# Reordering score copies and score products against the gated MLP in a layer's software pipeline

### Which function is being tuned?

```
h   = rms(layernorm(x), attn_norm_w)
q, k, v = h @ Wq, h @ Wk, h @ Wv
glog = log_sigmoid(h @ Wgk1 @ Wgk2 + bgk2) / 16
b   = cumsum(glog) within chunks of 64
A   = tril((q * exp(b) * scale) @ (k * exp(-b)).T)      # per head, per chunk
o   = A @ v + (q * exp(b) * scale) @ S                  # S: state carried over the chunks
o   = rms(o, gnorm_w) * silu(h @ Wg)
x2  = o @ Wo + layernorm(x)
n   = rms(x2, mlp_norm_w)
x1  = x + x2 + (silu(n @ W_gate) * (n @ W_up)) @ W_down
out = x1 + six_attention_nodes(layernorm(x1))
```

### What does the change do?

On VectorE, `scale_weights`, the score copies 0 and 1 and the first two `silu_gate` move behind the block that finishes the norm of group f and writes `hh`; among them, `silu_gate` now goes ahead of the score copies. On TensorE, the score products of tiles 2 and 3 move behind the MLP's products of gate and up and ahead of the transposes of h.

```
--- before.py
+++ after.py
@@ -837,17 +837,6 @@
                     dve.wait_ge(A["ss_ok"].sem, A["ss_ok"].at(k))
                     dve.tensor_scalar(ve2, ss, 1.0 / D, RMS_EPS, ALU.mult, ALU.add).then_inc(A["ve2_ok"].sem, 1)
                     newton(dve, ve2, rr2, rt2, k, "r2a", "r2b", "r2c", "rstd2_ok")
-                if isinstance(i, int) and i == 1:
-                    scale_weights()
-                if i is not None:
-                    scores(i, 0)
-                    scores(i, 1)
-                if j is not None:
-                    silu_gate(j, 0)
-                    silu_gate(j, 1)
-                    if f is None and i is None and k is None:
-                        maxes(stages(2)[2], 0)
-                        maxes(stages(2)[2], 1)
                 if f is not None:
                     newton(dve, ve, rr, rt, f, "ra", "rb", "rc", "rstd1_ok")
                     dve.wait_ge(A["rstd1_ok"].sem, A["rstd1_ok"].at(f))
@@ -866,6 +855,17 @@
                 if isinstance(i, int) and i == 0:
                     dve.wait_ge(L["wo_in"], 16)
                     dve.tensor_scalar(wo[:, :], wo[:, :], cols[:, 2:3], 0.5, ALU.mult, ALU.mult)
+                if isinstance(i, int) and i == 1:
+                    scale_weights()
+                if j is not None:
+                    silu_gate(j, 0)
+                    silu_gate(j, 1)
+                    if f is None and i is None and k is None:
+                        maxes(stages(2)[2], 0)
+                        maxes(stages(2)[2], 1)
+                if i is not None:
+                    scores(i, 0)
+                    scores(i, 1)
                 if j is not None:
                     times_up(j, 0)
                     times_up(j, 1)
@@ -1182,10 +1182,6 @@
                         heads_scores(i, t)
                 if k is not None and f is not None or i is not None and k is not None:
                     transpose_n(k)
-                if i is not None:
-                    for t in range(2, TPI):
-                        pe.wait_ge(A["am_ok"], TPI * i + t - 1)
-                        heads_scores(i, t)
                 if j is not None:
                     if f is None and i is None and k is None:
                         scores(stages(2)[2], 0)
@@ -1201,6 +1197,10 @@
                 if k is not None and f is None and i is None:
                     transpose_n(k)
                     project_qk(stages(1)[1])
+                if i is not None:
+                    for t in range(2, TPI):
+                        pe.wait_ge(A["am_ok"], TPI * i + t - 1)
+                        heads_scores(i, t)
                 if f is not None:
                     pe.wait_ge(A["h_ok"], f + 1)
                     if k is not None:
```

### Where does the old version spend its time?

One profiled execution on the slowest core, in us unless ns is written; L12 is line 12 of the kernel. 1 busy time (PEld: TensorE's weight loads), 2 busy tenths in 40 slices (PEclk: granted clock), 3 DMA queues, 4 the chain that ended last, 5 costly groups with the idle time before them and its releaser, 6 DMA issues.

```text
span 1182.8 us, 28000 instructions
## 1 busy us (share of the span) xinstructions
PE 1116.4 (94%) x10236; PEld 778.9 (66%) x10236; DVE 838.9 (71%) x1857; ACT 739.1 (62%) x1597; POOL 428.5 (36%) x848
## 2 busy tenths in 40 slices
PE   5789999977999999999999999999999999999995
PEld 3466555544676677777777777677777777777773
DVE  3556788755677777777777788777777777777783
ACT  4333556642576666666766677666666766666674
POOL 3211111113333333333333378733333333433375
PEclk9688999988899999999999999999999999999999
DMA  8000000005656665666566666765666666566640
GB/s 220 1 1 1 1 0 0 0 1 80 83 84 92 89 93 83 94 94 88 88 95 92 84 92 103 108 91 83 96 94 86 87 98 90 84 96 93 85 69 24
DMA packets 83549, 87.02 MB, mean 74 GB/s; under 512 B 11482, under 2 KB 69342, under 8 KB 83422
## 3 DMA queue, kind: packets, MB, share of 16 engines
q1 hardware_dynamic: 82254, 83.17, 48.5%
q0 software_dynamic: 848, 2.11, 1.1%
q10 hardware_dynamic: 320, 0.05, 0.0%
HBM read 6.51 MB, written 2.10 MB: 7 GB/s over the span
## 4 chain that ended last, share of the span: by engine, by line
PE 80%; POOL 6%; DVE 5%; issue 4%; ACT 3%; DMA 1%; SPq 0%; POOLq 0%; ACTq 0%; DVEq 0%
PE bank L1137 72%; PE bank L1446 3%; PE bank L1453 3%; DVE region L933 1%; DVE region L1050 1%; PE bank L1419 1%; POOL out L597 1%; POOL region L422 1%; POOL xall L424 1%; DVE region L967 1%; POOL region L420 1%; POOL hl L539 1%; DMA wa<-in_L_attn_Wg 1%; PE bank L1279 0%; ACT region L739 0%
## 5 line engine op out<-in xcount | busy, mean ns | idle before, releaser
L739 ACT ACTIVATE region<-bank 128x512 f32<-128x512 f32 x768 | 416.9, 595 | 262.7 <-PE bank L1137 250.7
L1050 DVE TENSOR_REDUCE region<-bank 128x2 f32<-128x512 f32 x768 | 491.9, 681 | 79.3 <-PE bank L1137 79.1
L1137 PE MATMUL bank<-st 48*128 48x256 f32 x3072 | 376.5, 352 | 5.2 <-DVE region L1050 5.1
L1137 PEld LDWEIGHTS bank<-st 48*128 48x128 f32 x3072 | 267.0, 190 | 84.5 <-issue 30.6
L1137 PE MATMUL bank<-region 128*32 128x256 f32 (+5 forms) x3586 | 262.2, 379 | 4.7 <-issue 1.5
L539 POOL TENSOR_TENSOR hl<-qk,one_col 128x512 fp32r<-128x512 f32 x96 | 99.8, 1039 | 409.9 <-ACT qk L706 409.9
L1137 PEld LDWEIGHTS bank<-region 128*32 128x32 f32 (+3 forms) x3586 | 131.4, 115 | 95.0 <-issue 24.8
L1137 PE MATMUL bank<-mst,ones 64*128 64x512 bf16 x768 | 151.1, 389 | 0.2 <-ACT region L739 0.2
L542 POOL TENSOR_TENSOR hl<-qk,hl 128x512 fp32r<-128x512 f32 x96 | 122.9, 1280 | 7.5
L1066 DVE COPY mrows<-bank 24x256 bf16<-24x256 bf16 x96 | 26.7, 279 | 98.5 <-PE bank L1419 98.3
L1058 DVE COPY region<-bank 128x512 f32<-128x512 f32 x96 | 64.3, 670 | 2.7 <-PE bank L1137 2.7
(11 more groups left out here) (194 smaller groups left out, 1415.1 us busy)
## 6 DMA issues: line engine op xcount, KB each, us to landing
st<-hl SPq DMA_DIRECT2D x576, 128.0 KB, 4.6
mst<-mrows SPq DMA_DIRECT2D x192, 6.0 KB
out<-xall POOLq DMA_DIRECT2D x15, 128.0 KB, 3.8
xall<-in_L_attn_hidden_states SPq DMA_DIRECT2D x1, 768.0 KB, 6.8
cst<-in_constants SPq DMA_DIRECT2D x1, 514.5 KB, 3.8
xT<-in_L_ffn_Wq SPq DMA_DIRECT2D x1, 384.0 KB
xT<-in_L_ffn_Wk SPq DMA_DIRECT2D x1, 384.0 KB
xT<-in_L_ffn_Wv SPq DMA_DIRECT2D x1, 384.0 KB
```

Source lines behind the costliest of these rows:

```text
L739: act.activation(to, x_bank(x, k, e)[:, :].rearrange("p (j q) -> p j q", j=2), ACT.Exp).then_inc(B["exp_ok"], 1)
L1050: dve.tensor_reduce(mx[s.n % 2][:, to:to + 2], s_bank(s, k, e)[:, :].rearrange("p (j k) -> p j k", j=2), AX_X, ALU.max, negate=True).then_ ...
L1137: return pe.matmul(o, w, x, start=start, stop=stop, skip_group_check=skip)
```

### How fast was the old version?

| | us |
|---|---|
| median of three runs | 1186.14 |
| lowest, highest | 1184.64, 1186.98 |
| the profiled execution, own time | 1184.64 |
| its span in the profile | 1182.8 |
| PE (TensorE) busy | 1116.4 (94%) |
| DVE (VectorE) busy | 838.9 (71%) |
| ACT (ScalarE) busy | 739.1 (62%) |
| POOL (GpSimd) busy | 428.5 (36%) |
| PE share of the chain that ended last | 80% |

### Did it help?

Slower: a run takes 1.1% more time than it did.

The changed kernel takes 1198.43 us (median of 4 runs, 1196.95 to 1199.43), the kernel before 1185.39 us beside it (4 runs). The ratio is 1.0111 with a 95% interval of 1.0089 to 1.0134: the change costs about 13 us, which is 1.1% and clear of the noise. The span in the profile grew from 1182.8 to 1197.7 us, with the same 28000 instructions.

A forecast was written before the change was run, and what follows sets the result against it. The prediction took TensorE's chain from L1262 to L1209 in the first stage's full slots as the bound. Full slots 11.5, plus slot n = 1 1.5, minus slot n = 0 3, gave 10 us more: 1196 us, range 1188 to 1207.

The forecast's parts named there:

- main mechanism: First stage, full slots: GpSimd's multiply and add hold VectorE's h block, first SiLU at 134.55, TensorE idles 2.3 us.
- the full slots: First stage, n = 2 to 6, all of f, i, k and j present: five slots give 11.5 us more.
- slot 1: Slot n = 1, VectorE: the folding of weights waits behind the h block, about 1.5 us more.
- slot 0: Slot n = 0: h block finishes before GpSimd's run, TensorE's 3.96 us wait for L861 mostly vanishes, about 3 us less.
- The length of a slot: Full slot, L1262 to L1209 on TensorE: L1209 starts at about 141.1 instead of 138.81, 2.3 us later.
- a wait of 0.7 us between them: TensorE, full slots: second gate product waits 0.7 us, as two mask copies (1.60 us) precede the product with up.
- the fall of the clock: Whole kernel: new gaps could let the granted clock fall; the range allows for this in part, no separate size.
- The strongest other side: GpSimd doesn't hold the block; 0.9 us idle a slot, 0.84 us wait filled, first slot returns 4 us: 1184 us.

### Why was the prediction right, and which of its terms were off?

The forecast was 1196 us, slower, with a range of 1188 to 1207 us; 1198.43 was measured. Direction, place and main mechanism hold; the terms for the full slots, for slot 1 and for slot 0 had other sizes, and that the total came within 2.5 us of the forecast is in part luck: the full slots cost 17.0 us where 11.5 were forecast, and slots 0 and 1 gave back more than they were to.

**The main cause: TensorE waits for VectorE's h block, which GpSimd holds.** In each of the five full slots TensorE now wants the products with up at once, and for them VectorE's gated SiLU; but VectorE first works through the h block, the small operations that finish the norm and write h, and GpSimd's L527 and L530 run at the same moment. The block took 3.86 us instead of 2.0 (L935 1.00 us and L937 1.20 us instead of 0.17), and TensorE idled 2.61 us ahead of the first product with up. By this sum 1.86 us of the idle time are the hold, and the other 0.75 us are the new order alone. Each step of this had been forecast, the idle time as 2.3 us. The hold by L530 is shown by a run that only shortened that addition: L937 fell to 0.38 us, the idle time to 1.80 us, a full slot by 0.8 us where the clock fell as before, and the kernel to 1191.72 us, while the same cut in the kernel before left its slot at 27.0 us. The hold by L527 (0.83 us) is read from the rows, and the block took 2.0 us when GpSimd was made to wait for it. The Trainium skill, "SBUF — State Buffer", section "Who interferes with whom", states that a VectorE operation with two inputs in SBUF contends with a GpSimd operation that reads SBUF, and that the port pair they share is an exclusive lock. The rows agree: L935 ends at 132.06 us, with L527 at 132.05, and in the kernel before the SiLU L974, with one input in PSUM, took 1.29 us for two beside L530, as it takes 1.28 without it.

**The length of a slot: forecast 2.3 us more, measured 3.3.** Idle time 2.61 us, products 5.33 us instead of 3.87, less the 0.84 us wait that was filled: 2.61 + 1.46 - 0.84 = 3.23 us, and 3.31 between the marks. The forecast had two errors here. It let the h block end 1.1 us behind GpSimd's addition, and it was 1.45 us, because two more small operations stand ahead of the last four. And it took the products at full clock with a wait of 0.7 us between them, 4.58 us. The product behind the wait came as forecast: it loaded its weights 2.58 us after the first started, against 2.64, as the slower first products only filled part of the wait. But from there to the late score products it took 2.75 us where the forecast had 1.94: the granted clock was 0.56 in the 3 us behind the idle time and 0.83 in the 2.4 us after them. What the clock costs is seen where only L530 had been shortened: the slot in which the clock stayed up was 28.5 us, two in which it fell 29.5 and 29.6. The forecast had the fall of the clock only as a reason for the upper end of its range; it happened in every full slot.

**What moving the late score products costs.** The forecast counted a wait of 0.7 us between the products. With TensorE's part of the change alone, in a slot in which the clock stays up, waits of 0.61 and 1.11 us came and 0.84 us went: 1.0 us a slot, 1192.34 us, ratio 1.0037. The rest of the loss, two thirds of it, needs VectorE's part. With VectorE's part alone the kernel took 1217.51 us, since TensorE then waits 3.84 us for the score copies.

**Slot n = 1, forecast 1.5 us, measured 5.3 us and given back.** The folding of weights did wait behind the h block, TensorE idled 1.64 us there, and the clock, 0.56 from 56 to 66 us where it had been 1.00, stretched the rest. The stretch between this slot's L1209 and the next slot's first transposes then was 5.0 us shorter, because from 76 to 86 us the clock was 1.00 instead of 0.53. The sum is 0.2 us. That the lower clock merely changed places is what two profiles show; no run separates it. The place also moves without any change of order on VectorE or TensorE: with only L530 cut in the kernel before, slot 2's first transposes started at 103.55 us instead of 98.60.

**Slot n = 0, forecast 3 us less, measured 3.7.** The h block was all but done when GpSimd's copies began (its last four operations took 1.38 us instead of 1.11 beside them), and L1209 no longer waited 3.96 us. With this one step alone the kernel was 0.17% faster, the interval going from 0.40% faster to 0.05% slower, so a gain in the total is not shown. In the profile of TensorE's part alone, with VectorE's old order, the hold of 4.76 us didn't occur at all: there GpSimd's products began 1.29 us behind the start of L933, where in the kernel before it was 0.39 us. Whether that is the reason stays open.

**The strongest other side** was that GpSimd doesn't hold the block, TensorE idles 0.9 us and the kernel ends at 1184 us. The runs exclude its condition. They also set a bound to its use: when GpSimd was made to wait for the h block, the kernel took 1200.36 us (1189.85 to 1201.41), no better than with the hold; in the profile of its fastest run the block took 2.0 us, but TensorE then idled 2.30 us ahead of the MLP transposes. No run removed the whole hold at no cost.

The terms together: four slots at 3.33 us and slot 2 with 3.72 are 17.0 us, slot 0 gives back 3.7, slots 0 to 1 another 0.7 by the clock, slot 1 adds 0.2, one more stretch of lower clock, between the transposes of h of slot 5 and the MLP transposes of slot 6, adds 1.7 (21.5 us where the slot before had 19.8), and slot 0 began 0.95 us later: 17.0 - 3.7 - 0.7 + 0.2 + 1.7 + 0.95 = 15.5 us, as measured at L1209 of slot 6, and 14.9 us between the spans. The medians differ by 13.0 us. The 1.7 us don't come from the change: one full slot is 1.7 us longer than its neighbours as well in the profiles of TensorE's part alone (29.7 us against 28.0) and of the h block moved in slot 0 alone (28.7 against 27.0).

### What carries over to other kernels?

Before moving a run of small VectorE operations, look at what GpSimd does at the new place: operations of 0.17 us with both inputs in SBUF can each wait for the end of a GpSimd operation of over 1 us. When TensorE is the engine that sets the time, ask of a new order which product it now wants first, and move that product's producer ahead, not behind other work; one half of such a change alone can be far worse than both (1217.51 us against 1198.43). Count an idle time of TensorE of the size seen here, 1.8 to 2.6 us, with what follows it, since the products behind it may run at the lower clock. Compare like slots and not only totals: shortening L530 brought the total back to within 0.2% of the kernel before, but its full slots were still 1.5 to 2.6 us longer.

### What did the runs show of the hardware that was not expected?

- The granted clock fell right behind idle times of 2.61 us in all five full slots of the changed kernel, and behind idle times of 1.80 us in four of five slots; behind 0.61 and 1.11 us, with TensorE's part alone, it was 1.00 in slots 3 to 6. In slot 2 of that kernel, behind a wait of 0.95 us, it was 0.72 from 106 to 112 us. The products took 5.40 us instead of 3.87. The Trainium skill, "TensorE: Matmul & The Clock Gate", section "What's actually happening", gives two ratios only, half and full, that is 1.2 and 2.4 GHz; stretches that are wholly in one level read 0.50 and 1.00 here, which agrees.
- The clock also fell with no idle time of TensorE ahead of it: to 0.50 from 172 to 175 us in the kernel with the h block moved in slot 0 alone, whose TensorE was busy without a gap from 164.2 us on.
- Which VectorE operations GpSimd holds is seen in slot n = 0 of the changed kernel. While GpSimd's twelve products ran, L877, which reads PSUM, took its usual 1.61 us for six; L889, with both inputs in SBUF, took 2.77 us instead of 1.24:

```profile
31.03 1.61 DVE L877 SCALAR_TENSOR_TENSOR region<-bank,region,cst 64x128 f32<-64x128 f32 x6
...
32.67 2.77 DVE L889 SCALAR_TENSOR_TENSOR region<-region 64x128 f32<-64x128 f32 x4
```

- A held operation isn't always let in between two GpSimd operations. In the kernel before, L933 waited 4.76 us through a whole run of twelve short products; with TensorE's part alone L933 met only the copies ahead of that run, and L859, also with both inputs in SBUF, got in after the first product. The cause of the difference is open. First the kernel before, and below "..." TensorE's part alone:

```profile
29.77 4.76 DVE L933 TENSOR_TENSOR region<-region 128x8 f32<-128x8 f32 x1
...
29.57 0.35 DVE L933 TENSOR_TENSOR region<-region 128x8 f32<-128x8 f32 x1
...
30.97 0.33 DVE L859 TENSOR_TENSOR region<-region 128x4 f32<-128x4 f32 x1
```
